# Self attention's values in one-pass products of rounded parts and remainders

**Trace summary.** How to read it: one execution, slowest core, us unless ns; L and a number is a source line. 1 busy time by engine, 2 the same in 40 slices (tenths; PEclk the granted TensorE clock), 3 DMA queues, 4 the chain that set the end, 5 groups by cost and what they waited for, 6 DMA issues and landing times.

```text
span 239.8 us, 5239 instructions
## 1 busy us (share of the span) xinstructions
PE 232.7 (97%) x2032; PEld 197.4 (82%) x2032; DVE 130.8 (55%) x348; ACT 114.8 (48%) x262; POOL 58.7 (24%) x94
## 2 busy tenths in 40 slices
PE   7999999999999999999989999999999999999993
PEld 6899876787778777877865397999999999999992
DVE  3798655446543645356135652322547766858573
ACT  1459732332433233332224231765852869878670
POOL 1667445333344242441040001512200000000000
PEclk9999999999999999999999999999999999999999
DMA  5986000000000000009942514280037477988501
GB/s 132 353 289 209 0 1 3 3 0 0 3 3 0 4 0 3 0 0 183 351 111 73 178 28 150 46 300 8 3 107 241 163 260 281 327 287 273 168 0 48
DMA packets 20863, 27.51 MB, mean 115 GB/s; under 512 B 5464, under 2 KB 16480, under 8 KB 20832
## 3 DMA queue, kind: packets, MB, share of 16 engines
q1 hardware_dynamic: 20480, 26.88, 34.8%
q10 hardware_dynamic: 352, 0.22, 0.3%
HBM read 26.84 MB, written 0.26 MB: 113 GB/s over the span
## 4 chain that ended last, share of the span: by engine, by line
PE 95%; DMA 1%; issue 1%; DVE 1%; POOL 0%; DVEq 0%; SPq 0%; ACT 0%
PE bank L738 13%; PE bank L747 12%; PE bank L1121 11%; PE bank L1197 6%; PE bank L797 6%; PE bank L776 5%; PE bank L762 5%; PE bank L964 3%; PE bank L1062 3%; PE bank L1089 3%; PE bank L679 3%; PE bank L698 3%; PE bank L1096 3%; PE bank L1069 3%; PE bank L1203 3%; PE bank L1051 2%
## 5 line engine op out<-in xcount | busy, mean ns | idle before, releaser
L586 POOL TENSOR_SCALAR p_sb<-p_sb,rrec 128x320 f32<-128x320 f32 x30 | 32.2, 1084 | 49.8 <-DVE rrec L1665 49.8
L1332 ACT ACTIVATE p_sb<-s_sb,nmax_s 128x320 f32<-128x320 f32 x32 | 17.7, 555 | 40.1 <-DVE nmax_s L1651 40.1
L1121 PE MATMUL bank<-xg,eW 128*128 128x128 f32 x224 | 26.2, 275 | 0.0
L1121 PEld LDWEIGHTS bank<-xg,eW 128*128 128x128 f32 x224 | 25.6, 192 | 0.3 <-issue 0.3
L1680 DVE COPY v_ctx<-bank 128x512 f32<-128x512 f32 x16 | 11.1, 692 | 21.9 <-PE bank L747 21.9
L1651 DVE CUSTOM_DVE_ANT_0 s_sb<-bank,neg_mask 128x320 f32<-128x320 f32 x32 | 14.4, 488 | 10.4 <-PE bank L762 10.3
L1508 ACT ACTIVATE hT<-bank,vec_cols 128x128 f32<-128x128 f32 x56 | 17.8, 365 | 3.1 <-PE bank L1121 1.6
L1948 DVE TENSOR_TENSOR eW_low<-eW,eW_high 128x2048 fp32r<-128x2048 f32 x7 | 16.0, 2291 | 4.6 <-ACT eW_high L1514 4.6
L738 PE MATMUL bank<-xT_high,Wk_high 128*128 128x256 f32 x80 | 17.7, 302 | 0.0
L1322 ACT ACTIVATE kT<-bank 128x512 f32<-128x512 f32 x16 | 9.6, 602 | 14.8 <-PE bank L738 14.8
L776 PEld LDWEIGHTS bank<-ident,p_sb 128*128 128x128 f32 x96 | 10.3, 140 | 7.5 <-issue 7.4
(11 more groups left out here) (244 smaller groups left out, 485.1 us busy)
## 6 DMA issues: line engine op xcount, KB each, us to landing
eW<-in_L_ffn_W SPq DMA_DIRECT2D x16, 1024.0 KB, 5.7
aW<-in_L_attn_W SPq DMA_DIRECT2D x2, 1024.0 KB, 7.2
Wq<-in_L_xattn_Wq SPq DMA_DIRECT2D x2, 512.0 KB, 6.2
Wk<-in_L_xattn_Wkv SPq DMA_DIRECT2D x2, 512.0 KB, 7.4
keys<-in_ctx SPq DMA_DIRECT2D x4, 256.0 KB, 3.2
Wv<-in_L_xattn_Wkv SPq DMA_DIRECT2D x1, 1024.0 KB, 6.6
Wout<-in_L_xattn_Wout SPq DMA_DIRECT2D x1, 1024.0 KB, 8.6
aWV<-in_L_attn_W_V SPq DMA_DIRECT2D x2, 512.0 KB, 5.9
```

The source lines that it names most:

```text
L586: pool.tensor_scalar(here, here, rrec[:, j:j + 1], None, ALU.mult).then_inc(p_scaled, 1)
L1121: last = pe.matmul(bank[f % 4][:, 0:tokens], eW1[k][:, d, f * P:(f + 1) * P], tokens_in[:, d, :], start=(d == 0), stop=(d == DT - 1))
L1332: act.activation(p_sb[:, b % 2, j, data_cols(b)], s_sb[:, j, :], ACT.Exp, bias=nmax_s[:, j:j + 1], scale=-1.0, accum_out=rsum[:, n:n + 1]) ...
```

**Starting point.**

| what | value |
|---|---|
| median of three runs (lowest, highest) | 241.93 us (241.66, 242.39) |
| profiled execution, its own time | 241.59 us |
| its span in the trace | 239.8 us |
| TensorE busy (PE) | 232.7 us, 97% |
| VectorE (DVE), ScalarE (ACT), GpSimd (POOL) busy | 130.8, 114.8, 58.7 us |
| granted TensorE clock | 0.999 |

**Task.**

```python
def _cos_attention(y, W_Q, W_K, W_V, W_O):
    q = jnp.einsum('btd,idh->btih', y, W_Q)
    k = jnp.einsum('btd,idh->btih', y, W_K)
    V = jnp.einsum('btd,idh->btih', y, W_V)      # (256 x 256) @ (256 x 1024)
    q = jnp.tanh(q) * (PI / 4)
    k = jnp.tanh(k) * (PI / 4)
    cos_k, sin_k = (jnp.cos(k), jnp.sin(k))
    cos_KV = jnp.cumsum(cos_k * V, axis=1)
    sin_KV = jnp.cumsum(sin_k * V, axis=1)
    ...
y = _layer_norm(x, ln1_w, ln1_b)
x = x + _cos_attention(y, W_Q, W_K, W_V, W_O)
```

**Change tried.** z and W_V are each split in a part rounded to fp32r, copied by ScalarE, and the remainder of the rounding (fp32 minus the rounded part): of z by GpSimd, of W_V by VectorE, one half d behind each of the first two layer norms. Each bank is then the sum of six fp32r products: high z by high W_V, low z by high W_V, high z by low W_V, for both d, three in each of the two calls that held one fp32 product. The new tiles lie in storage that hT and xg take later.

```diff
@@ -315,6 +315,10 @@
         m1h = sb("m1h", [P, FT, TOK])
         acc = sb("acc", [P, TT, D])
         xfT = sb("xfT", [P, DT, TOK])
+        with ExitStack() as before:
+            sb = sb_in(before)
+            aWV_high, aWV_low = [sb(k, [P, DT, INNER], F32R) for k in ("aWV_high", "aWV_low")]
+        sb = sb_in(ctx)
         hT = sb("hT", [P, 2, FT, TOK])
         g_max = sb("g_max", [P, TT, 8])
         g_nmax = sb("g_nmax", [P, TT])
@@ -336,6 +340,10 @@
         few = sb("few", [1, 1])
         moe_plan = sb("moe_plan", [1, 1], I32)
         ident_r = sb("ident_r", [P, P], F32R)
+        with ExitStack() as before:
+            sb = sb_in(before)
+            zT_high, zT_low = [sb(k, [P, DT, TOK], F32R) for k in ("zT_high", "zT_low")]
+        sb = sb_in(ctx)
         xg = sb("xg", [P, DT, (NE - 1) * P])
         spread = sb("spread", [P, NE - 1, TOK], F32R)
         cwT = sb("cwT", [NE, TOK])
@@ -388,6 +396,7 @@
         ln_var, ln_rstd, z_ready = sem("ln_var"), sem("ln_rstd"), sem("z_ready")
         ln_rstd1 = sem("ln_rstd1")
         zt_done, zt_act = sem("zt_done"), sem("zt_act")
+        zt_high, zt_low, awv_high, awv_low = sem("zt_high"), sem("zt_low"), sem("awv_high"), sem("awv_low")
         wo_done, wo_evac, aqk_done, av_done = sem("wo_done"), sem("wo_evac"), sem("aqk_done"), sem("av_done")
         tanh_ready, trig_ready, v_read, ksum_done = sem("tanh_ready"), sem("trig_ready"), sem("v_read"), sem("ksum_done")
         fold_ready, k_own_ready, q_own_ready = sem("fold_ready"), sem("k_own_ready"), sem("q_own_ready")
@@ -626,10 +635,17 @@
                 short_path()
             with pool.Else():
                 full_path()
+            def low_z(tt):
+                at = slice(tt * P, (tt + 1) * P)
+                pool.wait_ge(zt_high, tt + 1)
+                pool.tensor_tensor(zT_low[:, :, at], zT[:, :, at], zT_high[:, :, at], ALU.subtract).then_inc(zt_low, 1)
+
             for tt in range(TT):
                 pool.wait_ge(ln_var, tt + 1)
                 inverse_root_twice(ln_ve[:, tt:tt + 1], ln_r[:, tt:tt + 1], ln_mv[:, tt, 1:2], neg_half[:, 0:1], ln_rstd)
+            low_z(0)
             inverse_root(ln_ve1[:], ln_r1[:], ln_mv[:, :, 1], neg_half[:, 0:TT], ln_rstd1)
+            low_z(1)
             for tt in range(TT):
                 pool.wait_ge(ln_var, TT + tt + 1)
                 inverse_root(ln_ve[:, tt:tt + 1], ln_r[:, tt:tt + 1], ln_mv[:, tt, 1:2], neg_half[:, 0:1], ln_rstd)
@@ -959,10 +975,22 @@
                                              aWO[:, d, :].rearrange("p (h i) -> p i h", i=NH)[:, i, :], ident[:], start=True, stop=True)
                 last.then_inc(wo_done, 1)
 
-            def self_values(tt, n, d):
-
-                return pe.matmul(bank[2 * tt + n][:], zT[:, d, tt * P:(tt + 1) * P], aWV[:, d, n * 512:(n + 1) * 512],
-                                 start=(d == 0), stop=(d == DT - 1))
+            def self_values(tt, n, half):
+
+                at, cols = slice(tt * P, (tt + 1) * P), slice(n * 512, (n + 1) * 512)
+                terms = [(zT_high, aWV_high, 0), (zT_high, aWV_high, 1), (zT_low, aWV_high, 0),
+                         (zT_low, aWV_high, 1), (zT_high, aWV_low, 0), (zT_high, aWV_low, 1)]
+                for m in range(3 * half, 3 * half + 3):
+                    z, w, d = terms[m]
+                    if m == 0:
+                        pe.wait_ge(zt_high, tt + 1)
+                        pe.wait_ge(awv_high, 1)
+                    if z is zT_low:
+                        pe.wait_ge(zt_low, tt + 1)
+                    if w is aWV_low:
+                        pe.wait_ge(awv_low, d + 1)
+                    last = pe.matmul(bank[2 * tt + n][:], z[:, d, at], w[:, d, cols], start=(m == 0), stop=(m == 5))
+                return last
 
 
             def key_sums():
@@ -996,7 +1024,6 @@
             pe.wait_ge(zt_act, 1)
             query_keys(0)
             turn_z(0, 1)
-            pe.wait_ge(ld_awv, 16 * DT)
             self_values(0, 0, 0)
             pe.wait_ge(zt_act, TT)
             query_keys(1).then_inc(aqk_done, 1)
@@ -1450,7 +1477,15 @@
                                              bias=vec_cols[:, bias + d:bias + d + 1], scale=vec_cols[:, w + d:w + d + 1])
                 ins.then_inc(zt_act, 1)
 
+            act.wait_ge(ld_awv, 16 * DT)
+            act.activation(aWV_high[:], aWV[:], ACT.Copy).then_inc(awv_high, 1)
+
+            def high_z(tt):
+                act.wait_ge(zt_act, tt + 1)
+                act.activation(zT_high[:, :, tt * P:(tt + 1) * P], zT[:, :, tt * P:(tt + 1) * P], ACT.Copy).then_inc(zt_high, 1)
+
             read_out_z(0, 0, zT, V_LN1W, V_LN1B)
+            high_z(0)
             def read_wo(g, of):
                 act.wait_ge(wo_done, g + 1)
                 act.activation(woT[:, 2 * g:2 * g + 2, :], bank[of][:].rearrange("p (j d) -> p j d", j=2), ACT.Copy).then_inc(wo_evac, 1)
@@ -1462,6 +1497,7 @@
             read_wo(0, 4)
             read_wo(1, 5)
             read_out_z(0, 1, zT, V_LN1W, V_LN1B)
+            high_z(1)
             act.wait_ge(aqk_done, 1)
             act.activation(th[:], bank[7][:, 0:TT * 2 * NH].rearrange("p (t n) -> p t n", t=TT), ACT.Tanh).then_inc(tanh_ready, 1)
             read_self_values(0, 0)
@@ -1808,6 +1844,8 @@
                 dve.wait_ge(wout_done, tt + 1)
                 link(dve.tensor_tensor(x1[:, tt, :], bank[tt][:, 0:D], x_tok[:, tt, :], ALU.add))
                 layer_norm(0, tt, z_sb, x1)
+                dve.wait_ge(awv_high, 1)
+                dve.tensor_tensor(aWV_low[:, tt, :], aWV[:, tt, :], aWV_high[:, tt, :], ALU.subtract).then_inc(awv_low, 1)
             dve.wait_ge(ln_rstd1, 1)
             for tt in range(TT):
                 normalize(xl[:, tt, :], x1[:, tt, :], ln_mv[:, tt, 0:1], ln_r1[:, tt:tt + 1])
```

**Effect.** Change in run time: +0.76%.

| | before | after |
|---|---|---|
| median, 12 runs each | 241.56 us (241.01 to 243.93) | 243.55 us (242.1 to 245.88) |
| profiled execution: its time, its span | 241.59, 239.8 us | 244.03, 242.3 us |
| TensorE, ScalarE busy | 232.7, 114.8 us | 232.5, 118.5 us |

The ratio is 1.0076, 95% interval 1.0042 to 1.011: the kernel became slower by 0.8%. The ratio leaves out the longest execution of the kernel after, 245.88 us, which ran in a slower state at a mean granted clock of 0.981.

A forecast was written before the change was run, and what follows sets the result against it. TensorE was taken to set the end, with a second thread through VectorE and q_spread beside it. About 0.5 us at the key sums and 0.5 us before q_spread start L1019 about 1.0 us earlier: 240.9 us, range 240.2 to 241.8.

The forecast's parts named there:

- the rounding of W_V lies in ScalarE's idle time: On ScalarE, the copy rounding W_V was taken to fit in time when the engine is idle, with no cost given.
- VectorE's remainders cost no more than 0.3 us off the path: On VectorE, the subtractions making W_V's remainders were to cost at most 0.3 us, outside the chain that sets the time.
- the price of GpSimd's remainder: GpSimd's remainder of z, half a 1.27 us 128x512 pass: estimated 0.7 us; its second may hold VectorE's trigonometric steps 0.2 us.
- The products: On TensorE, 24 one-pass products at 0.24 us (5.8 us) replace about 7 us of plain fp32, saving about 1.3 us.
- The second thread: Beside TensorE's chain: tanh, VectorE's trigonometric steps, key sums, q_own, q_spread, needed before L1019, which starts about 1.0 us earlier.
- The slower ending that was foreseen: GpSimd's first remainder takes 2 us or more, TensorE stands in the third product, the thread moves back: 243.0 us; slower 0.09.

**Why the prediction was wrong.**

The forecast was 240.9 us, 0.4% under the 241.93 us of the first three executions; the kernel became slower by 0.8%, 243.55 us against 241.56.

**The main cause: the rounding of W_V stands on ScalarE right behind the branch between the two attention paths, where ScalarE pauses.** In the profile after the change ScalarE stood idle for 4.78 us ahead of it, ended by nothing that the profile shows, though W_V had landed by 115.5 us, before the pause began. The rounding ended at 124.56, VectorE's remainder and then the second layer norm waited for it, and the attention weights started at 138.25 us instead of 135.90. With the branch, and the path that is not taken, left out on ScalarE alone the rounding began at 117.80 with no pause and the kernel took 1.0017 (0.999 to 1.0045) of the time before; with the branch kept and the rounding moved into the path that is taken, ahead of the jump out of it, 1.0004 (0.9984 to 1.0025).

**The step that failed first was "the rounding of W_V lies in ScalarE's idle time".** The idle time was read off the kernel before as 6.4 us up to the read-out of zT at 123.99, ended by TensorE. The row names what ended the wait, not from when the engine could have begun: a 128x1 copy put there in the kernel before, waiting for nothing, ran 2.70 us after ScalarE's last instruction. Of the room, between 2.1 and 4.8 us were taken in the four executions that show it, by the pause. "VectorE's remainders cost no more than 0.3 us off the path" fell with it: the first one stood on the chain with 1.23 us, after VectorE had waited 2.85 us for the rounding. With the MLP's weight load held back the time was 1.0021 (0.9999 to 1.0042), and the pause 2.07 us in the shortest execution, the only one profiled. One of the two code queues moved 12 packets in the whole execution of the kernel after and 10 with the branch left out. That the pause is code being fetched fits this; it is argued and not shown, as no view names the packet ScalarE waited for and no DMA moved anything in the last 1.6 of the 4.78 us. The Trainium skill, page "Runtime: NRT & Kernel Launch", section "Instruction fetch mechanics", says that a taken branch to a target outside the engine's two-page window forces a DMA fetch of that page before execution goes on. The runs agree with that as far as they go, with 2.1 to 4.8 us behind the branch and no pause without it, but none shows where the target lay.

**The loss may have more than one link.** With VectorE's remainders put behind both layer norms, and ScalarE's rounding left behind the branch, the time stayed at 1.0071 (1.0035 to 1.0108). So taking away the wait in VectorE's order, which the profile's chain shows, did not bring the time back. Whether the late ScalarE then costs by another way, or the remainders do in their new place, is open: the only profile of that run is its shortest execution, 242.0 us, which shows little of the loss.

**The second step that failed was the price of GpSimd's remainder: "an estimated 0.7 us", and 0.2 us by which its second one may hold VectorE's first trigonometric steps.** The first one took 0.72 us in the kernel after, where it ran apart from VectorE's subtractions, and 1.32 to 1.80 us in the three runs where it was asked for while VectorE subtracted W_V's parts. With the rounding in time, VectorE's subtraction ended at 126.42 and GpSimd's pass, asked for at 125.52, at 127.02: 0.6 us behind it, as if it had waited for the whole of it. The inverse root and VectorE's normalisations stand behind it, so the cosine ended at 131.85 instead of 131.22. The Trainium skill, page "SBUF — State Buffer", section "SBUF: two separate sides", says that VectorE, with two SBUF inputs, and GpSimd take a shared port pair as a lock for a whole instruction. The timing of VectorE's subtraction and GpSimd's pass above agrees with that. Putting the inverse root first only swapped the victim: it took 1.58 us, and TensorE waited for the remainder (241.46 us against 241.61). VectorE paid too: the two normalisations ahead of its trigonometric steps took 1.13 to 1.16 us beside a remainder of z in all six kernels that have one, 0.73 us before.

**What held.** The products: one call of them went from 1.05 to 0.89 us in the chain; 0.16 us for each of eight calls would be 1.3 us, as forecast. The second thread: with the rounding in time, 3.93 us lay between the cosine's end and the weights instead of 4.68, a gain of 0.75 us where 1.0 was forecast. About half of it was given back ahead of the cosine: counted from the end of the last attention products, the cosine ended 0.37 us later and the weights started 0.38 us earlier than before. The timing shows none of that rest, so even without the main cause the time was that of before.

**What came near by chance.** The slower ending that was foreseen, 243.0 us, had GpSimd's first remainder at 2 us or more and TensorE standing in the third product. In the kernel after this remainder took 0.72 us, and TensorE stood still for 1.99 us ahead of the second turn of z, waiting for VectorE.

**What to carry to other kernels.**

An engine's idle time behind a branch is not free room: find out from when the engine can run there, with a tiny instruction that waits for nothing, or put the new work ahead of the branch. When a split gives two engines a pass each at the same moment, VectorE and GpSimd above all, price the pass where both run, and see what stands behind it in both orders.

**What the runs showed of the hardware.**

- ScalarE's first instruction behind a taken branch came 2.07, 2.70, 4.07 and 4.78 us after the last one before it, in four executions; without the branch at once.
- A GpSimd subtraction of 128x256 took 0.72 us apart from VectorE's subtractions and 1.32 to 1.80 us beside VectorE's subtraction of 128x1024; an inverse root on 128x2 went from 0.71 to 1.58 us in the same way. VectorE's two normalisations of 128x256 took 0.73 us alone and 1.13 to 1.16 us beside GpSimd's subtraction.
- In the profile after the change TensorE's granted clock fell after a window in which it did nothing. Windows of the kernel after (us, then busy time and instructions of PE, PEld, DVE, ACT and POOL, the clock, the DMA share, GB/s):

```profile
126.80:128.60 1.80, 0.00 (x0) 0.00 (x0) 0.83 (x3) 0.00 (x0) 1.51 (x4) 1.00 0.25 73
...
129.60:130.60 1.00, 1.00 (x5) 0.60 (x4) 0.14 (x1) 0.76 (x2) 0.92 (x3) 0.50 0.00 0
130.60:131.60 1.00, 1.00 (x5) 0.90 (x5) 0.94 (x2) 0.23 (x1) 0.72 (x2) 0.50 0.00 0
...
132.60:133.60 1.00, 1.00 (x6) 0.81 (x5) 0.93 (x6) 0.54 (x1) 0.00 (x0) 1.00 0.00 0
```

The clock is at half, the 1.2 GHz level, for these two windows and back in the last. It fell 6 us behind the start of the rounding, so it is not what made ScalarE late. In the other profiles, those with pauses of 2.07 and 4.07 us among them, the clock stayed at full between 120 and 136 us.
